# Reciprocal square roots by GpSimd's power and one Newton round, in place of a bit trick and three rounds on the vector engine

## The diff under test

`rsqrt` is split in two. GpSimd computes v * scale + eps and raises it to the power -0.5 (`root`), in two instructions; the vector engine then does one Newton round (`polish`), three instructions. Semaphores hand the work over and back. This is done at all roots: two of `normalise`, two for the tokens, the two of the recurrence (upper and lower tiles), the one over eight tiles at the start of `ternary_ffn`, and five in `h_scales`.

```diff
-def rsqrt(nc, link, out, v, scale, eps, scratch):
-    V, n = nc.vector, out.shape[-1]
-    a, t = scratch[:, 0:n], scratch[:, n:2 * n]
-    link(V.tensor_scalar(a, v, scale, eps, ALU.mult, ALU.add))
-    link(V.tensor_scalar(t.bitcast(U32), a.bitcast(U32), 1, None, ALU.logical_shift_right))
-    link(V.tensor_scalar(out.bitcast(U32), t.bitcast(U32), -1.0, RSQRT_SEED, ALU.mult, ALU.add))
-    for _ in range(3):
-        link(V.tensor_tensor(t, out, out, ALU.mult))
-        link(V.scalar_tensor_tensor(t, t, -0.5, a, ALU.mult, ALU.mult))
-        link(V.scalar_tensor_tensor(out, t, 1.5, out, ALU.add, ALU.mult))
+def root(nc, out, a, v, scale, eps, power, shifted, done):
+    G, pool = nc.gpsimd, nc.gpsimd
+    sem, count = shifted
+    G.tensor_scalar(a, v, scale, eps, ALU.mult, ALU.add).then_inc(sem, 1)
+    pool.wait_ge(sem, count)
+    G.tensor_tensor(out, a, power[:, 0:out.shape[-1]], ALU.pow).then_inc(done, 1)
+
+def polish(nc, link, out, a, t):
+    V = nc.vector
+    link(V.tensor_tensor(t, out, out, ALU.mult))
+    link(V.scalar_tensor_tensor(t, t, -0.5, a, ALU.mult, ALU.mult))
+    link(V.scalar_tensor_tensor(out, t, 1.5, out, ALU.add, ALU.mult))
...
@@ attention_and_experts, GpSimd
+            channel_root(1, FIRST)
+            channel_root(2, REST)
+            token_root(3, FIRST)
             pool.wait_ge(abs_added, 1)
             nc.gpsimd.partition_all_reduce(abs_all[:, :], abs_sum[:, :], P, bass.bass_isa.ReduceOp.add).then_inc(abs_summed, 1)
...
             pool.sem_inc(y_free, 1)
+            token_root(4, REST)
             for t in range(NT):
                 pool.wait_ge(z_ready, t + 1)
...
                 bring_back(io["slot_y"])
+            pool.wait_ge(moments_ready, ROOTS)
+            root(nc, scan_rstd[:, 0:4], scratch[:, 0:4], scan_mv[:, 0:4, 1], 1.0, LN_C_EPS, minus_half,
+                 (shifted_root, ROOTS), root_ready)
...
@@ attention_and_experts, vector engine
-            token_scales(FIRST)
+            token_moments(FIRST)
 
             row_max(6)
             dve.wait_ge(abs_summed, 1)
...
-            make_tokens(FIRST)
+            make_tokens(3, FIRST)
...
-            settle()
+            ins.then_inc(moments_ready, 1)
             add_back(NT * TOPK - 2)
-            rsqrt(nc, link, scan_rstd[:, 0:4], scan_mv[:, 0:4, 1], 1.0, LN_C_EPS, scratch)
             add_back(NT * TOPK - 1)
+            rooted(ROOTS, scan_rstd[:, 0:4])
             step(add_last(5))
             step(add_last(7))
...
@@ scan, vector engine
             step(V.tensor_scalar(minus_mean[:, :], mv[:, 4:NT, 0], -1.0, None, ALU.mult))
-            rsqrt(nc, link, rstd[:, 4:NT], mv[:, 4:NT, 1], 1.0, LN_C_EPS, scratch)
+            dve.wait_ge(lower_root, 1)
+            polish(nc, link, rstd[:, 4:NT], scratch[:, 0:4], scratch[:, 4:8])
...
@@ ternary_ffn, GpSimd
+            pool.wait_ge(moments_ready, 1)
+            root(nc, cols(RSTD, 0, NT), scratch[:, 0:NT], mv[:, :, 1], BOTH_SCALE, BOTH_EPS, minus_half,
+                 (shifted_root, 1), root_ready)
             pool.wait_ge(rstd_ready, 1)
...
+            for i, (t0, t1) in enumerate(H_GROUPS):
+                pool.wait_ge(hsq_ready, t1)
+                if i:
+                    pool.wait_ge(hscale_ready, i)
+                root(nc, cols(HRMS, t0, t1), scratch[:, 0:t1 - t0], cols(HSS, t0, t1), 1.0 / W1, RMS_EPS, minus_half,
+                     (shifted_root, i + 2), root_ready)
...
@@ ternary_ffn, vector engine
             def h_scales(t0, t1):
+                n = t1 - t0
                 dve.wait_ge(dve_step, done[0])
-                dve.wait_ge(hsq_ready, t1)
-                rsqrt(nc, link, cols(HRMS, t0, t1), cols(HSS, t0, t1), 1.0 / W1, RMS_EPS, scratch)
+                dve.wait_ge(root_ready, 2 + H_GROUPS.index((t0, t1)))
+                polish(nc, link, cols(HRMS, t0, t1), scratch[:, 0:n], scratch[:, n:2 * n])
                 quant_scale(t0, t1, HRMS, HMAX, HA, HQ, Y_SCALE).then_inc(hscale_ready, 1)
```

More of the change, by code:

```diff
@@ L71, in shared_sources @@
             io["sdown"].rearrange("(k p) c -> p k c", p=P))
-RSQRT_SEED = 1597463007.0
-def rsqrt(nc, link, out, v, scale, eps, scratch):
-    V, n = nc.vector, out.shape[-1]
-    a, t = scratch[:, 0:n], scratch[:, n:2 * n]
-    link(V.tensor_scalar(a, v, scale, eps, ALU.mult, ALU.add))
-    link(V.tensor_scalar(t.bitcast(U32), a.bitcast(U32), 1, None, ALU.logical_shift_right))
-    link(V.tensor_scalar(out.bitcast(U32), t.bitcast(U32), -1.0, RSQRT_SEED, ALU.mult, ALU.add))
-    for _ in range(3):
-        link(V.tensor_tensor(t, out, out, ALU.mult))
-        link(V.scalar_tensor_tensor(t, t, -0.5, a, ALU.mult, ALU.mult))
-        link(V.scalar_tensor_tensor(out, t, 1.5, out, ALU.add, ALU.mult))
+def root(nc, out, a, v, scale, eps, power, shifted, done):
[9 more added lines that the diff above has]
+    link(V.scalar_tensor_tensor(out, t, 1.5, out, ALU.add, ALU.mult))
 CHUNK = 1536
@@ L119, in attention_and_experts @@
         bias_hi, bias_lo = keep["bias_hi"], keep["bias_lo"]
-        scan_mv, scan_rstd = keep["scan_mv"], keep["scan_rstd"]
+        scan_mv, scan_rstd, minus_half = keep["scan_mv"], keep["scan_rstd"], keep["minus_half"]
         raw_first = sb("raw_first", [P, 2, PIECE])
@@ L283, in attention_and_experts @@
         dve_step = sem("dve_step")
+        moments_ready = sem("moments_ready")
+        shifted_root = sem("shifted_root")
+        root_ready = sem("root_ready")
         raw_in = [sem(f"raw_in{j}") for j in range(RING)]
@@ L322, in attention_and_experts @@
         AHEAD = 5
+        ROOTS = 5
         MARKS = 2
@@ L437, in _, with stretch, channel_root, token_root @@
             pool.memset(minus_round[:, :], -ROUND).then_inc(const_ready, 1)
+            pool.memset(minus_half[:, :], -0.5).then_inc(const_ready, 1)
+            pool.wait_ge(const_ready, 8)
+            def stretch(tiles):
+                return slice(tiles[0], tiles[-1] + 1), slice(0, len(tiles))
+            def channel_root(i, tiles):
+                t, n = stretch(tiles)
+                pool.wait_ge(moments_ready, i)
+                root(nc, rstd[:, t], scratch[:, n], mv[:, t, 1], 1.0, LN_C_EPS, minus_half, (shifted_root, i), root_ready)
+            def token_root(i, tiles):
+                t, n = stretch(tiles)
+                pool.wait_ge(moments_ready, i)
+                root(nc, rstd1[:, t], scratch[:, n], mv1[:, t, 1], BOTH_SCALE, BOTH_EPS, minus_half, (shifted_root, i), root_ready)
+            channel_root(1, FIRST)
+            channel_root(2, REST)
+            token_root(3, FIRST)
             pool.wait_ge(abs_added, 1)
@@ L1026, in _, with rooted, normalise @@
             V = nc.vector
-            def normalise(tiles):
+            def rooted(i, out):
+                n = out.shape[-1]
+                dve.wait_ge(root_ready, i)
+                polish(nc, link, out, scratch[:, 0:n], scratch[:, n:2 * n])
+            def normalise(i, tiles):
                 t0, t1 = tiles[0], tiles[-1] + 1
@@ L1034, in normalise @@
                 for t in tiles:
-                    step(V.bn_aggr(mv[:, t, :], stats[:, t, :]))
-                settle()
-                rsqrt(nc, link, rstd[:, t0:t1], mv[:, t0:t1, 1], 1.0, LN_C_EPS, scratch)
+                    ins = V.bn_aggr(mv[:, t, :], stats[:, t, :])
+                ins.then_inc(moments_ready, 1)
+                rooted(i, rstd[:, t0:t1])
                 for t in tiles:
@@ L1063, in add_attention, with token_moments, make_tokens @@
                 step(V.bn_stats(stats[:, s, :], x_tm[:, s, :]))
-            def token_scales(tiles):
-                t0, t1 = tiles[0], tiles[-1] + 1
+            def token_moments(tiles):
                 settle()
                 for t in tiles:
[L1069 to L1073, removed]
+                    ins = V.bn_aggr(mv1[:, t, :], stats[:, t, :])
+                ins.then_inc(moments_ready, 1)
+            def make_tokens(i, tiles):
+                rooted(i, rstd1[:, tiles[0]:tiles[-1] + 1])
                 for i, t in enumerate(tiles):
@@ L1234, in _ @@
             dve.sem_inc(hid_ready, 2)
-            normalise(FIRST)
-            normalise(REST)
+            normalise(1, FIRST)
+            normalise(2, REST)
             dve.wait_ge(w_in, 9 * 16)
-            dve.wait_ge(const_ready, 7)
+            dve.wait_ge(const_ready, 8)
             step(V.tensor_copy(place16[:, :], places[:, :]))
@@ L1291, in _ @@
             add_attention(7)
-            token_scales(REST)
-            make_tokens(REST)
+            token_moments(REST)
+            make_tokens(4, REST)
             lo(0, 1, 1)
@@ L1371, in _ @@
             for i, t in enumerate(UPPER):
-                step(V.bn_aggr(scan_mv[:, i, :], stats[:, t, :]))
-            settle()
+                ins = V.bn_aggr(scan_mv[:, i, :], stats[:, t, :])
+            ins.then_inc(moments_ready, 1)
             add_back(NT * TOPK - 2)
-            rsqrt(nc, link, scan_rstd[:, 0:4], scan_mv[:, 0:4, 1], 1.0, LN_C_EPS, scratch)
             add_back(NT * TOPK - 1)
```

(30 more changed lines are left out.)

## What the kernel has to compute

```python
x = x + L0_conv(ln_c(x))        # three 1x1 convolutions, softmax attention of 256 positions
t = tokens(x)
t = t + L0_ffn(ln_t(t))         # RMS norm, router, 4 of 16 experts (512 -> 1024 -> 512) and a shared one
x = image(t)
x = x + L1_conv(ln_c(x))        # recurrence over 16 rows, down and up: relu(W @ carry + b) + row
t = tokens(x)
t = t + L1_ffn(ln_t(t))         # RMS norm, ternary weights, silu(gate) * up, RMS norm of h (1408 wide), down
x = image(t)

def ln_c(v, eps=1e-06):         # ln_t is the same with eps=1e-05
    return (v - mean(v)) / sqrt(var(v) + eps)

def rmsnorm(x, eps=1e-6):
    return x * lax.rsqrt(jnp.mean(x * x, axis=-1, keepdims=True) + eps)
```

## Baseline

| | |
|---|---|
| time, median of 3 runs | 994.48 us (990.11 to 999.56) |
| span of the profiled execution | 990.2 us |
| PE busy | 924.9 us (93%), 7568 instructions |
| DVE (vector engine) busy | 636.5 us (64%), 1299 instructions |
| ACT (ScalarE) busy | 543.1 us (55%), 857 instructions |
| POOL (GpSimd) busy | 149.4 us (15%), 174 instructions |
| chain that ended last, by engine | DVE 4%; PE 4%; ACT 1%; issue 1% |

### One profiled run, no edit

One profiled execution on the slowest core, in us unless ns is written; L12 is line 12 of the kernel. 1 busy time (PEld: TensorE's weight loads), 2 busy tenths in 40 slices (PEclk: granted clock), 3 DMA queues, 4 the chain that ended last, 5 costly groups with the idle time before them and its releaser, 6 DMA issues. The chain is left out here.

```text
span 990.2 us, 20477 instructions
## 1 busy us (share of the span) xinstructions
PE 924.9 (93%) x7568; PEld 609.5 (62%) x7569; DVE 636.5 (64%) x1299; ACT 543.1 (55%) x857; POOL 149.4 (15%) x174
## 2 busy tenths in 40 slices
PE   5998996999999999999999999999999969984897
PEld 4545543667866766866777767777774438762453
DVE  5388786547755545655556755655674985667776
ACT  3685776456754545654556655655663303233775
POOL 0000101101220220120211120121114731002000
PEclk9999998999999999999999999999999998997999
DMA  8870656777877566686568767866877620000001
GB/s 279 272 259 1 244 168 162 238 222 235 272 249 219 183 216 217 233 247 220 197 214 272 242 232 222 258 227 216 271 231 265 184 82 3 4 3 1 1 22 65
DMA packets 165566, 181.93 MB, mean 184 GB/s; under 512 B 54769, under 2 KB 133105, under 8 KB 165522
## 3 DMA queue, kind: packets, MB, share of 16 engines
q1 hardware_dynamic: 152882, 147.35, 46.7%
q0 software_dynamic: 9936, 32.12, 9.9%
q10 hardware_dynamic: 2704, 1.87, 0.6%
HBM read 155.09 MB, written 14.68 MB: 171 GB/s over the span
## 5 line engine op out<-in xcount | busy, mean ns | idle before, releaser
L1094 DVE SCALAR_TENSOR_TENSOR w_lo<-raw_first,w_hi 128x1024 f16<-128x1024 f32 x144 | 172.7, 1219 | 52.6 <-ACT w_hi L585 52.6
L852 PE MATMUL pa<-x,w_hi 128*128 128x256 f16 (+2 forms) x576 | 171.2, 297 | 3.7 <-DMA x<-early 2.6
L853 PE MATMUL pa<-x,w_hi 128*128 128x256 f16 (+2 forms) x576 | 171.3, 297 | 0.0
L854 PE MATMUL pa<-x,w_lo 128*128 128x256 f16 (+2 forms) x576 | 171.2, 297 | 0.0
L852 PE MATMUL pb<-x,w_hi 128*128 128x256 f16 (+2 forms) x576 | 170.6, 296 | 0.0
L853 PE MATMUL pb<-x,w_hi 128*128 128x256 f16 (+2 forms) x576 | 170.6, 296 | 0.0
L854 PE MATMUL pb<-x,w_lo 128*128 128x256 f16 (+2 forms) x576 | 170.6, 296 | 0.0
L1101 DVE SCALAR_TENSOR_TENSOR between<-pb,between 128x320 f32<-128x320 f32 (+1 forms) x144 | 74.0, 514 | 131.9 <-ACT between L589 131.9
L585 ACT ACTIVATE w_hi<-raw_first 128x1024 f16<-128x1024 f32 x144 | 147.8, 1050 | 14.3 <-PE pt L854 12.9
L1094 DVE SCALAR_TENSOR_TENSOR w_lo<-raw_last,w_hi 128x1024 f16<-128x1024 f32 x72 | 87.7, 1218 | 59.3 <-ACT w_hi L585 59.3
L593 ACT CAST early<-between 128x320 f16<-128x320 f32 (+1 forms) x144 | 68.4, 475 | 95.0 <-DVE between L1101 95.0
(11 more groups left out here) (292 smaller groups left out, 1606.3 us busy)
## 6 DMA issues: line engine op xcount, KB each, us to landing
raw_first<-in_gate_up SPq DMA_DIRECT2D x96, 512.0 KB, 4.9
raw_last<-in_gate_up SPq DMA_DIRECT2D x32, 512.0 KB, 4.0
raw_first<-in_down SPq DMA_DIRECT2D x32, 512.0 KB, 5.4
raw_last<-in_down SPq DMA_DIRECT2D x32, 512.0 KB, 3.6
chunks<-in_f SPq DMA_DIRECT2D x16, 704.0 KB, 5.6
slot_y<-chunks POOLq DMA_DIRECT2D x16, 512.0 KB, 3.3
chunks<-in_f SPq DMA_DIRECT2D x6, 768.0 KB, 4.6
raw_first<-in_sgate SPq DMA_DIRECT2D x6, 512.0 KB, 6.0
```

The source lines that it names most:

```text
L852: T.matmul(out, hi_a, hi_b, start=first, stop=False, **flags)
L853: T.matmul(out, hi_a, lo_b, start=False, stop=False, **flags)
L854: return T.matmul(out, lo_a, hi_b, start=False, stop=last, **flags)
L1094: V.scalar_tensor_tensor(w_lo[:, j % RING, c], raw[j % RING][:, c], W_SCALE, w_hi[:, j % RING, c], ALU.mult, ALU.subtract).then_inc(split_ ...
```

## On the chip

Run time stayed within half a per cent, up by 0.47%.

| | before | changed |
|---|---|---|
| time, median of 7 runs each | 993.64 us (989.75 to 999.56) | 998.06 us (996.88 to 999.25) |
| span of the profiled execution | 990.2 us | 996.7 us |
| DVE busy | 636.5 us | 619.6 us |
| POOL busy | 149.4 us | 162.7 us |

The ratio is 1.0047, 95% interval 1.0028 to 1.0067. The vector engine is busy 17 us less, and the kernel is slower. The execution in the trace of before is among that kernel's faster ones, so the two traces lie 6.5 us apart where the medians lie 4.4 us apart. The page after has these lines; the slices are now 24.9 us wide.

A forecast was written before the change was run, and what follows sets the result against it. The matrix engine was taken to bound most of the span, with the roots outside that stretch. Gains of 7 + 1 + 1 + 0.5 - 0.5 = 9 us from 994.5 gave 985.5; predicted 986 us, range 980.5 to 991.

The forecast's parts named there:

- a term of 0.5 us: Weight-scale reduction on GpSimd, early in the kernel: waiting behind a token root would give 0.5 us back.
- in the shadow of the vector engine: Four feed-forward tail roots: GpSimd nearly hidden beside the vector engine's maximum, 4 x 1.7, about 7 us gained.
- power: GpSimd's power instruction in each root: allowed 0.4 us as an estimate, with no profile row showing it.
- the round trip of the root over eight tiles: Fully exposed root: about 0.8 us with hand-backs, so 2.42 - 0.60 - 0.8 leaves 1.0 us gained.
- The other side: GpSimd's power takes some 3 us, eight-tile, chain and early roots lose, about 1000 us; slower by over 1%: chance 0.05.
- the two first roots: Among the first phase's four roots, before or beside long matrix and DMA work: 0.5 us gained for all four.
- the 1 us forecast there: Two roots around the recurrence's start: perhaps 1 us gained together, half of what the same sum allows.

## Review

### Why the prediction was wrong

The prediction was 986 us, 8 us faster, range 980.5 to 991. The kernel took 998.06 us against 993.64, ratio 1.0047. It gave the largest of its chances, 0.57, to a change within 1%, and 0.47% is within it; but it meant a gain that falls short of 1%, so this came by luck and not by its working.

**The main cause: one small root stands ahead of the all-reduce in GpSimd's stream.** The all-reduce sums the weights' absolute values over the partitions and stands some 66 us into the kernel. The prediction saw that it would wait for a root and priced that wait at 0.5 us. It cost 7 to 8 us of the kernel's time in the runs that isolate it. This is the step that turned the forecast gain into a loss: a term of 0.5 us covers no more than the root itself, and leaves out what GpSimd needs between a root and an all-reduce. GpSimd's 0.43 us all-reduce started 7.4 us after the power ahead of it had ended, while its input was ready and the vector engine waited 8.9 us; the kernel before started it at once after 63 us of waiting for the input, which hid this time. With this one root of twelve back on the vector engine the kernel took 989.3 us (ratio 0.9963); with this root alone moved it took 1001.1 us (1.0074); with the all-reduce ahead of the root the idle time, 9.95 us, came ahead of the root and the ratio stayed 1.0047; with the all-reduce replaced by a product with ones and all twelve roots on GpSimd it took 988.6 us (0.9964). The Trainium skill, "GPSIMD Engine Reference", section "2.1 Instruction dispatch", says that the first call to a freshly loaded kernel of GpSimd pays for loading its code, about 6 us, with no instruction visible in the profile. The traces agree that nothing is visible, and the time is longer here: 6.9 and 7.4 us on the way to the all-reduce, up to 10.2 us on the way back to ordinary arithmetic. That this time is code loading is a reading of that page; the runs show only when it is paid.

**The delay grew on its way to the matrix engine.** The first product of the shared expert started 10.6 us later than before, and 10.0 us later than with the one root back on the vector engine. The matrix engine, left idle twice for 3.5 and 4.4 us, had a granted clock of 0.67 from 80 to 90 us, against 1.00 before, and a product that takes 3.60 us took 6.18; three groups of matmuls took 4.5 us longer in all.

**The step that failed in the sum of gains: that GpSimd would be done in the shadow of the vector engine.** At the four roots of h on the chain GpSimd was to finish while the vector engine was still busy with the maximum, which would leave a gain of 1.7 us each, 7 us in all. Taking nine links away is worth 1.82 us each, as forecast, but at three of these roots the square sum comes only 0.3 to 0.5 us before the vector engine is free, and at the last 0.4 us after, and GpSimd's scaling (0.19 us), power (0.55 to 0.70 us) and two hand-overs come behind it. The vector engine waited 0.65, 0.86, 0.61 and 1.43 us; 7.3 less 3.55 is 3.7 us, and the traces show 3.5. The last phase's change alone gave 2.5 us (0.9975).

**The term that was mis-sized: power.** Power was set at 0.4 us, with no row for it; for eight columns it took 1.64 us, so the round trip of the root over eight tiles was 2.04 us in place of 0.8, and with 0.6 us of Newton round it is 0.2 us longer than the 2.42 us of the old root. An iota (a counting pattern) of 16 columns in 0.15 us, the row that the forecast leaned on, says nothing about an operation that costs GpSimd some 0.15 us more with every column.

**The other side was named with the wrong cause.** The prediction's way to about 1000 us was a power of 3 us. The kernel came near that time with a power of 0.5 to 1.6 us.

**What stays open.** With these three terms as measured, 7 to 8 us for 0.5, 3.5 for 7 and -0.2 for 1.0, the forecast gain of 9 us becomes a loss of some 3; the medians have 4.4. Of the phases before the last, the start gave 0.3 to 0.4 us at each of the two first roots, which did not carry on to the shared expert. The recurrence varied by 3 us between traces with its granted clock, so the 1 us forecast there can't be checked; a run that only moved GpSimd's idle time of 7.5 us away from its start showed no change (1.0016, 0.9998 to 1.0035).

### What to carry to other kernels

Before an operation is put into another engine's stream, look not only at how long that engine is idle but at what it gets ready in that idle time: on GpSimd a partition all-reduce behind ordinary arithmetic, or arithmetic behind an all-reduce, started 7 to 10 us late here, with "issue" as the only trace of it. Try first to shorten a chain of short dependent operations in place: two Newton rounds of three on the vector engine, with the sum over partitions on the matrix engine, gave 984.16 us (0.9945), and no kernel with roots on GpSimd was shown to be faster. With all twelve roots on GpSimd and the same sum it was 988.63 us (0.9964); the intervals overlap. Price a hand-over from the moment the last input is ready, and count its own operations in full.

### What the runs showed of the hardware

- GpSimd was idle, released by nothing visible, for 6.9 and 7.4 us before a partition all-reduce that followed ordinary arithmetic, and for 10.0 and 10.2 us before ordinary arithmetic directly behind an all-reduce; 6.7 to 7.6 us in four kernels where the way back was made later, at the start of the recurrence. Copies of three integer columns, memsets and DMA issues in between did not bring it on. A wait of 46 us for the input hid the way to the all-reduce, one of 26 us the way back.
- GpSimd's power of float32 took 547 ns for one column, 699 for two, 1032 for four and 1637 for eight, on 128 partitions; its multiply and add of one to eight columns took 0.19 to 0.21 us. At one root of four columns, that of the recurrence's upper tiles, they took 1.43 to 1.44 and 0.59 us instead, in all five kernels that had it on GpSimd.
- Two subtractions of the vector engine that take 0.29 us took 0.74 and 0.66 us while GpSimd ran 512-column operations beside them.
- The matrix engine's granted clock was 0.67 in the 10 us in which it came out of waits of 3.5 and 4.4 us, against 1.00 with one wait of 2.8 us; eight float32 matmuls of 512 columns took 6.18 us in place of 3.60.
